# Output projection in two halves of split products, value products for two pairs a step, values without a copy

## The edit

Step O takes two pairs of heads and fills a whole bank. ScalarE copies that bank to `oT_hi` in float32r, and VectorE subtracts it from the bank into `oT_lo`. W becomes two steps of four slices each, with three products per slice against `wo_hi` and `wo_lo`; the first half is added to the tokens, the second to that sum. The projection weights are split once, in HEAD, out of a tile (`kx`) that is cleared afterwards. ScalarE writes the values straight to `v_sb`. Some tiles now share their space with others (`ctxt` with `kx_tok`, `kxT` with `k_sin`, `noT` with `yT`), with the waits that this needs. The three lists of steps are new throughout; here only their form is shown.

```diff
-    x_hi=1, x_lo=1, proj_mm=6, ..., v_new=1, v_ready=1, ... O_mm=8, oT_ready=8, W_mm=1, y_ready=1,
+    x_hi=1, x_lo=1, proj_mm=5, V_mm=1, ..., v_ready=1, ... O_mm=4, oT_hi=4, oT_ready=4, W_mm=2, y_half=1, y_ready=1,
...
-        wo = sb("wo", [P, PAIRS, D])
+        wo_hi = sb("wo_hi", [P, PAIRS, D], F32R)
+        wo_lo = sb("wo_lo", [P, PAIRS, D], F32R)
-        oT = sb("oT", [P, PAIRS, L])
+        oT_hi = sb("oT_hi", [P, PAIRS // 2, L], F32R)
+        oT_lo = sb("oT_lo", [P, PAIRS // 2, L], F32R)
-        ctxt = sb("ctxt", [P, TT, D])
+        ctxt = kx_tok
-        kxT = sb("kxT", [P, KT, L])
+        kxT = k_sin
-        noT = sb("noT", [P, KT, L])
+        noT = yT
...
 # TensorE
                     elif kind == "O":
-                        pe.wait_ge(*at("pT_ready", b, 2 * p + 1))
+                        pe.wait_ge(*at("pT_ready", b, 4 * u + 3))
-                        for k in range(TT):
-                            for c in range(2):
-                                g = 2 * (p // 4) + c
-                                last = mm(psum[bank][c * HD:(c + 1) * HD, 0:L], v_sb[:, k, g * HD:(g + 1) * HD],
-                                          pT[:, p % 2, c, k, :], start=k == 0, stop=k == TT - 1)
+                        for m in range(2):
+                            for k in range(TT):
+                                for c in range(2):
+                                    g = 2 * (u // 2) + c
+                                    last = mm(psum[bank][c * HD:(c + 1) * HD, m * L:(m + 1) * L], v_sb[:, k, g * HD:(g + 1) * HD],
+                                              pT[:, m, c, k, :], start=k == 0, stop=k == TT - 1)
                     elif kind == "W":
-                        pe.wait_ge(*at("oT_ready", b, PAIRS - 1))
-                        for t in range(TT):
-                            for k in range(PAIRS):
-                                last = mm(psum[bank][:, t * D:(t + 1) * D], oT[:, k, t * P:(t + 1) * P], wo[:, k, :],
-                                          start=k == 0, stop=k == PAIRS - 1)
+                        pe.wait_ge(*at("oT_ready", b, 2 * h + 1))
+                        parts = ((oT_hi, wo_hi), (oT_lo, wo_hi), (oT_hi, wo_lo))
+                        for t in range(TT):
+                            for i in range(PAIRS // 2 * 3):
+                                k, (xs, ws) = i // 3, parts[i % 3]
+                                last = mm(psum[bank][:, t * D:(t + 1) * D], xs[:, k, t * P:(t + 1) * P], ws[:, PAIRS // 2 * h + k, :],
+                                          start=i == 0, stop=i == PAIRS // 2 * 3 - 1)
 # VectorE
+                    if kind == "wo_split":
+                        v.tensor_copy(wo_hi[:], raw_wo).then_inc(wo_split, 1)
+                        v.tensor_tensor(wo_lo[:], raw_wo, wo_hi[:].bitcast(F32), ALU.subtract).then_inc(wo_split, 1)
+                    elif kind == "O":
+                        half = slice(2 * (u % 2), 2 * (u % 2) + 2)
+                        dve.wait_ge(*at("oT_hi", b, u))
+                        v.tensor_tensor(oT_lo[:, half, :], bank[:].rearrange("p (m n) -> p m n", m=2), oT_hi[:, half, :].bitcast(F32),
+                                        ALU.subtract).then_inc(sem["oT_ready"], 1)
                     elif kind == "W":
-                        v.tensor_tensor(y[:], bank[:].rearrange("p (t n) -> p t n", t=TT), xtok[:], ALU.add).then_inc(sem["y_ready"], 1)
+                        if h == 0:
+                            v.tensor_tensor(y[:], sums, xtok[:], ALU.add).then_inc(sem["y_half"], 1)
+                        else:
+                            v.tensor_tensor(y[:], sums, y[:], ALU.add).then_inc(sem["y_ready"], 1)
 # ScalarE
                     elif kind == "V":
-                        nc.scalar.copy(v_new[:], bank[:].rearrange("p (t n) -> p t n", t=TT)).then_inc(sem["v_new"], 1)
+                        act.wait_ge(*at("O_mm", b - 1, 3))
+                        nc.scalar.copy(v_sb[:], bank[:].rearrange("p (t n) -> p t n", t=TT)).then_inc(sem["v_ready"], 1)
                     elif kind == "O":
-                        nc.scalar.copy(oT[:, p, :], bank[:, 0:L]).then_inc(sem["oT_ready"], 1)
+                        nc.scalar.copy(oT_hi[:, half, :], bank[:].rearrange("p (m n) -> p m n", m=2)).then_inc(sem["oT_hi"], 1)
 # GpSimd
-                    elif kind == "VC":
-                        g.tensor_copy(v_sb[:], v_new[:]).then_inc(sem["v_ready"], 1)
 # BODY, one period: the steps around the change
-    (2, 'O', 5), ... (2, 'O', 6), ... (2, 'O', 7), ... (1, 'VC'), ... (2, 'W'), ... (0, 'V'), ...
+    (2, 'O', 2), ... (2, 'O', 3), ... (1, 'V'), ... (2, 'W', 1), ... (1, 'O', 0), ... (1, 'O', 1), ... (1, 'W', 0), ...
```

More of the change, by code:

```diff
@@ L42 @@
     xT_loaded=16, xtok_loaded=16, ctx_loaded=16, ctxT_loaded=16, cell_loaded=64, kx_filled=128, vs_loaded=32, stored=16,
-    x_hi=1, x_lo=1, proj_mm=6, rot_prod=15, rot_sum=5, v_new=1, v_ready=1, kT_mm=1, k_ready=1, qT_mm=4, q_ready=4,
-    S_mm=8, s_neg=32, p_exp=32, p_recip=16, p_norm=16, T_mm=16, pT_ready=16, O_mm=8, oT_ready=8, W_mm=1, y_ready=1,
+    x_hi=1, x_lo=1, proj_mm=5, V_mm=1, rot_prod=15, rot_sum=5, v_ready=1, kT_mm=1, k_ready=1, qT_mm=4, q_ready=4,
+    S_mm=8, s_neg=32, p_exp=32, p_recip=16, p_norm=16, T_mm=16, pT_ready=16, O_mm=4, oT_hi=4, oT_ready=4, W_mm=2, y_half=1, y_ready=1,
     y_st=2, y_mv=2, y_eps=3, y_rstd=1, x1_norm=1, x1_ready=1, NX_mm=1, yT_ready=1, QX_mm=1, qx_prod=1, qx_rot=1, QXT_mm=1, qxT_ready=1,
@@ L66 @@
 BODY = [
[15 rows of a table removed]
-    (1, 'KXT'),
[15 rows of a table added]
 ]
 HEAD = [
-    (0, 'load_ctx'), (0, 'load_xT'), (0, 'loads', 0), (0, 'prep', 0), (0, 'loads', 1), (0, 'X'), (0, 'K'), (0, 'V'),
[19 rows of a table removed]
-    (2, 'qT', 0), (0, 'TX', 1, 1), (1, 'KXT'), (0, 'SX', 3), (1, 'load_cell'), (3, 'load_xT'), (1, 'mask'),
[29 rows of a table removed]
[20 rows of a table added]
+    (1, 'T', 10), (1, 'KXT'), (1, 'fill_kx'), (2, 'load_ctx'), (0, 'TX', 3, 0), (1, 'R', 13), (1, 'mask'),
[29 rows of a table added]
 ]
 TAIL = [
[29 rows of a table removed]
[27 rows of a table added]
 ]
@@ L175 @@
 EMPTIED = {
-    ("K",): ("rot_prod", 2), ("V",): ("v_new", 0),
+    ("K",): ("rot_prod", 2), ("V",): ("v_ready", 0),
     ("Q", 0, 1): ("rot_prod", 5), ("Q", 1, 1): ("rot_prod", 8), ("Q", 0, 2): ("rot_prod", 11), ("Q", 1, 2): ("rot_prod", 14),
-    ("kT",): ("k_ready", 0), ("W",): ("y_ready", 0), ("NX",): ("yT_ready", 0), ("QX",): ("qx_prod", 0), ("QXT",): ("qxT_ready", 0),
+    ("kT",): ("k_ready", 0), ("W", 0): ("y_half", 0), ("W", 1): ("y_ready", 0), ("NX",): ("yT_ready", 0), ("QX",): ("qx_prod", 0), ("QXT",): ("qxT_ready", 0),
     ("KP",): ("kx_prod", 0), ("VP",): ("vx_ready", 0), ("KXT",): ("kxT_ready", 0), ("NO",): ("noT_ready", 0),
@@ L183 @@
 EMPTIED.update({("qT", u): ("q_ready", u) for u in range(4)})
-EMPTIED.update({("O", p): ("oT_ready", p) for p in range(PAIRS)})
+EMPTIED.update({("O", u): ("oT_ready", u) for u in range(4)})
 EMPTIED.update({("T", n): ("pT_ready", n) for n in range(H)})
@@ L233, in build @@
         pre_pe = ctx.enter_context(nc.semaphore("pre_pe"))
+        wo_split = ctx.enter_context(nc.semaphore("wo_split"))
+        kx_cleared = ctx.enter_context(nc.semaphore("kx_cleared"))
         psum = [ctx.enter_context(nc.psum_tensor(f"bank{i}", [P, 512], F32)) for i in range(8)]
@@ L261, in build @@
         ident16 = sb("ident16", [P, P], BF16)
+        ones = sb("ones", [P, P])
         wsum = sb("wsum", [P, 3])
@@ L276, in build @@
         cellqf = sb("cellqf", [P, TT])
-        v_new = sb("v_new", [P, TT, KV * HD])
         v_sb = sb("v_sb", [P, TT, KV * HD])
@@ L331, in build @@
         raw_w = [hh[:].rearrange("p t n -> p (t n)")[:, 0:QKV], px[:].rearrange("p s h n -> p (s h n)")[:, 0:QKV]]
-        ones = yT[:, 0, 0:P]
-        bwide = oT[:].rearrange("p h n -> p (h n)")[:, 0:8 * P].rearrange("p (c k n) -> p c k n", c=4, k=KT)
+        bwide = hqT[:].rearrange("p t k n -> p (t k n)").bitcast(F32).rearrange("p (c k n) -> p c k n", c=4, k=KT)
+        raw_wo = kx[:].rearrange("p k h n -> p (k h n)").rearrange("p (k n) -> p k n", k=PAIRS)
         qk_bias = noT
-        tok_bias = [kx_tok, qx_tok]
-        sin_bias = [k_sin, q_sin]
+        tok_bias = [o_tok, qx_tok]
+        sin_bias = [y2, q_sin]
         first_loads = [
@@ L351, in build @@
              for dst, c in ((qk_bias[:, 0, :], "k"), (qk_bias[:, 1, :], "q"), (brow[:, 0, :], "v"), (brow[:, 1, :], "o"))], [
-            (wo[:], a["wo"].rearrange("(k p) n -> p k n", p=P)),
+            (raw_wo, a["wo"].rearrange("(k p) n -> p k n", p=P)),
         ], [
@@ L365, in build @@
         out_dram = out.rearrange("(b t p) d -> b p t d", t=TT, p=P)
-        POOL_CONSTS = 10
+        POOL_CONSTS = 8
         block = ctx.enter_context(nc.Block())
@@ L389, in run @@
                             sp.dma_start(dst, src).then_inc(later_loaded[g], 16)
+                    elif kind == "kx_clear":
+                        sp.wait_ge(kx_cleared, KT)
```

(105 more changed lines are left out.)

## The program it belongs to

```python
k = jnp.repeat(k, GROUPS, axis=1)          # 4 kv heads serve 16 heads of 64
v = jnp.repeat(v, GROUPS, axis=1)
...
attn = jax.nn.softmax(attn, axis=-1)
out = jnp.einsum('bhqk,bhkd->bhqd', attn, v)
out = out.transpose(0, 2, 1, 3).reshape(b, l, H * HD)
return out @ Wo                             # 256 x 1024 @ 1024 x 256 a batch
...
x = _layernorm(x + _L0_attn_ref(x, Wq, Wk, Wv, Wo), axis=-1)
```

## Baseline

| | before |
|---|---|
| time, median of 3 | 2368.91 us |
| profiled execution, its time | 2367.9 us |
| its span | 2366.1 us, 53992 instructions |
| TensorE matmul busy | 2263.7 us (96%), 17641 records |
| TensorE weight load busy | 1643.0 us (69%) |
| VectorE busy | 1853.2 us (78%) |
| ScalarE busy | 1565.2 us (66%) |
| GpSimd busy | 1218.5 us (51%) |
| granted TensorE clock, mean | 0.988 |

### Its profile

One profiled execution on the slowest core, in us unless ns is written; L12 is line 12 of the kernel. 1 busy time (PEld: TensorE's weight loads), 2 busy tenths in 40 slices (PEclk: granted clock), 3 DMA queues, 4 the chain that ended last, 5 costly groups with the idle time before them and its releaser, 6 DMA issues. The chain is left out here.

```text
span 2366.1 us, 53992 instructions
## 1 busy us (share of the span) xinstructions
PE 2263.7 (96%) x17641; PEld 1643.0 (69%) x17706; DVE 1853.2 (78%) x8005; ACT 1565.2 (66%) x4577; POOL 1218.5 (51%) x1422
## 2 busy tenths in 40 slices
PE   5889999999999999999999999999999999999985
PEld 4667677777777777777777777777777777777652
DVE  4868877788877778887778887777888777888855
ACT  2577666677666677666667766667766667776651
POOL 3445555554555555555555555555555555555521
PEclk9999999999999999999999999999999999999996
DMA  4010100111110110110111111011111011010100
GB/s 161 14 38 20 35 22 25 35 31 29 33 34 13 35 34 26 33 35 13 34 35 26 32 35 33 15 35 32 29 33 35 13 35 35 26 32 26 30 10 14
DMA packets 84660, 74.64 MB, mean 32 GB/s; under 512 B 18337, under 2 KB 79137, under 8 KB 84385
## 3 DMA queue, kind: packets, MB, share of 16 engines
q1 hardware_dynamic: 84384, 71.19, 10.9%
HBM read 45.98 MB, written 8.39 MB: 23 GB/s over the span
## 5 line engine op out<-in xcount | busy, mean ns | idle before, releaser
L1151 POOL TENSOR_TENSOR prob<-prob,precs 128x512 f32<-128x512 f32 x512 | 528.3, 1044 | 384.9 <-DVE precs L809 380.9
L1066 ACT ACTIVATE prob<-prob,nmax 128x256 f32<-128x256 f32 x1024 | 508.2, 498 | 227.9 <-DVE nmax L802 227.9
L1073 ACT COPY pT<-bank 128x512 f32<-128x512 f32 x512 | 298.9, 584 | 286.2 <-PE bank L441 280.7
L802 DVE CUSTOM_DVE_ANT_0 prob<-bank,alibi 128x256 f32<-128x256 f32 x1024 | 372.2, 419 | 140.1 <-PE bank L536 139.2
L1089 ACT ACTIVATE px<-px,nmx 128x128 f32<-128x128 f32 x1024 | 313.5, 392 | 73.2 <-DVE nmx L894 73.1
L441 PE MATMUL bank<-ident,prob 128*128 128x128 f32 x2048 | 314.6, 276 | 8.3 <-ACT pT L1073 7.1
L441 PEld LDWEIGHTS bank<-ident,prob 128*128 128x128 f32 x2048 | 238.6, 141 | 96.4 <-issue 55.8
L1142 POOL TENSOR_TENSOR qtok<-qtok,by_sin 128x512 f32<-128x512 f32 x128 | 163.4, 1276 | 255.2 <-DVE by_sin L792 255.0
L536 PE MATMUL bank<-kk,qq 64*128 64x256 f32 x2048 | 291.4, 403 | 0.9 <-DVE nmax L802 0.9
L554 PE MATMUL bank<-pT,v_sb 128*64 128x256 f32 x2048 | 277.6, 392 | 3.2 <-ACT oT L1078 2.4
L894 DVE CUSTOM_DVE_ANT_0 px<-bank,mask 128x128 f32<-128x128 f32 x1024 | 226.1, 286 | 18.4 <-PE bank L610 13.8
(11 more groups left out here) (187 smaller groups left out, 4489.1 us busy)
## 6 DMA issues: line engine op xcount, KB each, us to landing
ctxt<-in_ctx SPq DMA_DIRECT2D x32, 256.0 KB, 2.9
xT<-in_xT SPq DMA_DIRECT2D x32, 256.0 KB, 3.6
cT<-in_ctxT SPq DMA_DIRECT2D x32, 256.0 KB, 2.7
xtok<-in_x SPq DMA_DIRECT2D x32, 256.0 KB, 3.2
kx<-kxT SPq DMA_DIRECT2D x256, 32.0 KB, 2.0
vs<-vx SPq DMA_DIRECT2D x64, 128.0 KB, 2.4
out_y<-y SPq DMA_DIRECT2D x32, 256.0 KB, 2.1
cellk<-in_cell SPq DMA_DIRECT2D x32, 64.0 KB, 3.5
```

Of the source, the lines that this page charges most:

```text
L802: v.tensor_tensor_reduce(out=prob[:, (2 * p + q) % SLOTS, c, :], in0=psum[SCORES[c]][:, q * L:(q + 1) * L], in1=alibi[:, p % 2, c, :], sca ...
L1066: nc.scalar.activation(prob[:, (2 * p + q) % SLOTS, c, :], prob[:, (2 * p + q) % SLOTS, c, :], ACT.Exp, bias=nmax[:, i:i + 1], scale=-1.0, ...
L1073: nc.scalar.copy(pT[:, p % 2, :, :, q * P:(q + 1) * P].rearrange("p c k n -> p (c k) n"), bank[:].rearrange("p (c n) -> p c n", c=4)).then ...
L1151: g.tensor_tensor(prob[:, n % SLOTS, :, :], prob[:, n % SLOTS, :, :], precs[:, 2 * n:2 * n + 2].unsqueeze(2).to_broadcast([P, 2, L]), ALU. ...
```

## Expected

The prediction took TensorE to bound the kernel: 2368.9 us, less 56 us saved on the output projection and value products over 32 batches, plus 10 us for new waits, gives about 2323 us, range 2298 to 2352.

## On the chip

The kernel now needs 1.7% less time.

| | before | after |
|---|---|---|
| time, median | 2369.3 us (4 runs) | 2327.69 us (4 runs, 2325.54 to 2328.01) |
| ratio | | 0.9826, 95% interval 0.9809 to 0.9843 |
| profiled execution's span | 2366.1 us | 2326.2 us |
| period of the repeated part (start of W to start of W, mean of 24) | 70.09 us | 68.76 us |

The account below looks back on a forecast made before the run.

Parts of the forecast that it names:

- What leaves TensorE's queue leaves the span, as long as no wait takes its place.: Whole kernel: TensorE, busy 1081 of 1100 us, sets the time, so work taken off it shortens the span.
- The projection saves 1.25 us a batch.: Output projection on TensorE: 7.07 us a batch becomes 48 products in 5.6 us plus about 0.2, saving 1.25 us.
- new waits: TensorE waiting for VectorE, which feeds the scores and the normalization: 10 us of the gain taken back.
- the starts of the two steps: Output projection on TensorE: two starts instead of one add about 0.2 us a batch.
- The value products save 0.5 us a batch: Products with the values on TensorE: an estimated 0.5 us a batch saved, from 1.02 against about 0.86 us per eight records.
- four starts fewer: Products with the values on TensorE: the reason given for the estimated 0.5 us a batch saved.
- VectorE's 3.4 us more a batch: VectorE: four subtractions and a second sum add 3.4 us a batch, from 80% to about 87% busy, still not full.
- The sum: Whole kernel: 1.75 us a batch saved, 56 us in 32 batches, 10 us taken back, giving about 2323 us.
- The way to a slower kernel: VectorE's added work before row maxima and evictions: TensorE waits 2 us more per batch than saved, say 2400 us; slower 0.07.

## Looking back

### Why the prediction was right, and where its terms were off

The prediction said 2323 us (2298 to 2352); the kernel took 2327.69 us, against 2369.3 us before. The main cause is that TensorE, the one full engine (1585 of 1600 us busy in the repeated part before), spends 1.33 us less on each of 32 batches: 0.79 us less on the output projection, whose float32 products became three float32r products of high and low parts, and 0.61 us less on the value products, which now run two pairs at a time. A new wait of 0.16 us for VectorE is already taken off.

- **"What leaves TensorE's queue leaves the span, as long as no wait takes its place."** Right. Measured from start to start, the output projection shrank by 0.79 us a batch and the value products by 0.61; all other steps and waits together changed by +0.07, and the period went from 70.09 to 68.76 us. With the projection alone put back to float32 products the kernel took 2356.67 us, 29 us more. Waits did move: TensorE's wait for `pTx`, the transposed probabilities of the cross-attention (11.6 us in 1600, 23 times), is gone; one for `qx_tok`, its queries (5.3 us, 24 times), came, and a hidden one for `xq`, the quantized input of the feed-forward part. With the latter counted in W, the rest balances to +0.07 us, so neither the new order nor the waits explain the gain.

- **The projection saves 1.25 us a batch.** The mechanism was right, the size was off: this is the mis-sized term. It measured 0.79. Of the miss, 0.16 us came from taking the length of the float32 row, 7.07 us, which runs to a modelled end; to the next start it is 6.91. Another 0.18 is on the new side: 48 products go at 0.1205 us instead of the 0.117 of the key projection (5.78 against 5.6). The last 0.16 is TensorE's wait for `xq` behind the second half, which the prediction had put under new waits; without it the starts of the two steps cost 0.18, close to the 0.2 estimated. A float32 product of 256 columns costs 0.43 us (6.91 us for 16) and a float32r product 0.1205, a ratio of 3.6, so that three of the latter still win. The Trainium skill, FP8 and Floating Point Precision, section TensorE Precision Notes, gives true float32 as four passes, high by high to low by low; with 3.6 the trace agrees roughly.

- **The value products save 0.5 us a batch by "four starts fewer".** The size was near, 0.61 (the prediction's own 1.02 against 0.86 us gives 0.64, of which it took 0.5), but the mechanism was misnamed, so that part of the agreement is luck. With an own wait and an own signal for each pair, back to back, nothing came back (2326.98 us). With one other step between the two pairs the products took 8.12 us a batch again, as before the change, and the kernel 2343.46 us. What is paid is the border to a step that uses the array in another shape. Products on the two 128x64 tiles start in pairs, 0.216 us from pair to pair; the first pair of a group takes 0.267 and the last 0.317, 0.15 us more in all for each group that stands between other shapes. Eight groups a batch became four, which is the 0.61. The same shows on transposes of the whole array: the last one takes 0.11 us before a step of the same shape and 0.20 before one of another. The Trainium skill, TensorEngine Tiling (Array Packing), section Key Properties, states that a change of tiling mode drains TensorE; these runs agree, and give it a price of 0.15 us a group here, 0.05 at its start and 0.10 at its end.

- **VectorE's 3.4 us more a batch go unseen, 10 us for new waits.** Not quite unseen: VectorE rose from 81% to 88% of the repeated part, and once a period TensorE starts the transposes of `xq` 0.06 us after VectorE ends it, where before it lay ready for 2 us. That wait is 0.16 us a batch, an estimated 5 us in 32 batches, though TensorE's records show hardly any idle time there. Outside the repeated part there is more: without the subtraction and with the projection in float32 the kernel took 2351.77 us, against 2356.67 us with the projection in float32 and the subtraction kept, at an equal period (the former also has an own wait for each pair, which cost nothing). Together this is about the 10 us set aside. That the subtraction causes the wait for `xq` is worked out (in those two kernels it moves `xq` by 0.45 us), not shown by a run of its own.

- **The sum.** It came within 5 us partly by luck. TensorE's saving was put at 1.75 us a batch, 56 us, and the period fell by 1.33, 42.5 us; the 10 us taken back for waits cover most of the 13.5 between them, of which only about 5 are such a wait.

- **The way to a slower kernel** (VectorE's new work in front of other evictions, 2 us a batch, 2400 us) did not come true but was close by. With the subtraction done twice, another 2.75 us on VectorE a batch, the kernel took 2383.52 us: 1.86 us a period more, TensorE idle 0.69 us for `xq` and 0.57 for `o_tok`, the cross-attention's output, each time, while VectorE was still idle 11% of the time. An engine's busy share told little about that room. In particular VectorE spends 87.5 us of the span standing in front of the subtraction until ScalarE has copied the bank; idle time of that kind is not free for other work.

Why these products run at 0.1205 us and those of the key projection at 0.117 stays open; no run took it apart. The change of the values' way (no copy on GpSimd) and the shared tiles were not tried alone; they add no instruction to TensorE, and all other steps and waits together, the new order included, leave a net 0.07 us a batch.

### What to carry to other kernels

On a full TensorE, price a step from its start to the next step's start, in its present and in its new form; a record's own length holds a tail that overlaps, and a wait shorter than that tail is in no list of waits: compare the start with the end of what was waited for. Put products of the same array shape next to each other: merging two small groups saved 0.15 us each time, through the neighbour and not through the semaphores. Before adding work to a partly idle engine, look at which results on it TensorE needs soon; doubling the added work once shows how much room is left.

### What the runs showed of the hardware

- A met wait and a signal between two groups of products in one queue cost nothing measurable (16 records in 1.88 us with and without; 2326.98 against 2327.69 us).
- A step that uses the array in another shape than its neighbour costs time on both sides, here as medians from 400 to 2000 us. A group of four transposes of 128x128 takes 0.44 us to the next start between steps that use the whole array, 0.49 after a step on smaller tiles, 0.53 before one, and 0.59 with both. It is 0.53 before 64x128 and 64x64 tiles, and before 128x64 in the kernel before; before 128x32 it is 0.56. Such borders in the trace after:

```profile
1038.70 1.95 PE L558 MATMUL bank<-pT,v_sb 128*64 128x256 f32 x16
1040.58 0.66 PE L444 MATMUL bank<-ident,prob 128*128 128x128 f32 x4
1041.07 0.60 PE L444 MATMUL bank<-ident,kx_tok 128*128 128x128 f32 x4
1041.51 0.60 PE L444 MATMUL bank<-ident,px 128*128 128x128 f32 x4
1042.04 1.13 PE L610 MATMUL bank<-kx,qx 64*128 64x512 f32 x4
...
1057.50 1.13 PE L539 MATMUL bank<-kk,qq 64*128 64x256 f32 x8
1058.57 0.66 PE L444 MATMUL bank<-ident,ox 128*128 128x128 f32 x4
1059.15 1.95 PE L558 MATMUL bank<-pT,v_sb 128*64 128x256 f32 x16
```

The transposes at 1041.07, between others of their kind, take 0.44 us; those at 1040.58, behind value products, 0.49; those at 1041.51, before the cross-attention's scores, 0.53; those at 1058.57, between scores and value products, 0.58. The value products at 1038.70 take 1.88 us, which is 0.15 more than eight pairs at 0.216.

- VectorE was idle 12% of the repeated part after the change, and still made TensorE wait once a period for `xq`: 0.16 us, of which TensorE's records show only 0.6 us in 1600 as idle time.
